# A three-layer graph network: pad rows of the first tile take slots of the last tile

### What does this kernel compute?

```python
def _pna_layer(h, src, dst, Mw, Mb, Uw, Ub, ...):
    msg = jnp.concatenate([h[src], h[dst]], axis=-1) @ Mw.T + Mb
    deg = jax.ops.segment_sum(jnp.ones((msg.shape[0],), msg.dtype), dst, num_segments=N)
    s1 = jax.ops.segment_sum(msg, dst, num_segments=N)
    s2 = jax.ops.segment_sum(msg * msg, dst, num_segments=N)
    mx = jax.ops.segment_max(msg, dst, num_segments=N)
    mn = jax.ops.segment_min(msg, dst, num_segments=N)
    mean = s1 / deg[:, None]
    var = jax.nn.relu(s2 / deg[:, None] - mean * mean)
    std = jnp.sqrt(var + STD_EPS)
    agg = jnp.concatenate([mx, mn, std, var], axis=-1)
    logd = jnp.log(deg + 1.0)[:, None]
    h_neigh = jnp.concatenate([agg, agg * (logd / DELTA), agg * (DELTA / logd)], axis=-1)
    u = jnp.concatenate([h, h_neigh], axis=-1) @ Uw.T + Ub
    ...                                   # batch norm over the nodes, mixing product, leaky ReLU
    return out + h
```

### Which lines change?

The first 75 partitions of tile 0 hold pad rows, which used 8 slots for nothing. Their index entries are now the last 8 slots of the 75 nodes at the end of tile 24. That tile is gathered with 27 slots, so a layer has 406 gathers in place of 414. The sums and extremes that the pad rows of tile 0 arrive at are kept in `base`. In tile 24, they are moved down by 53 partitions: TensorE adds the sums by one more product with a shifted identity, and moves the extremes into PSUM bank 6 by four small products (which also bring the other rows' own extremes), from where VectorE takes them in. The transposed update now uses bank 7 alone in place of banks 6 and 7 in turn. The index load is four DMAs in place of one.

```diff
+    LENT = PLAN[0]
+    PLAN[T - 1] = KW - LENT
...
-        ident = sb("ident", [P, P])
+        wide = sb("wide_ident", [P, LAST + P])
+        ident, shift = wide[:, LAST:], wide[:, 0:P]
...
-            sp.dma_start(index[:, :, :], rank_dram[:, D:RW].bitcast(I32).rearrange("(t p) f -> p t f", p=P))\
-                .then_inc(s_infor, 16)
+            by_rank = rank_dram[:, D:RW].bitcast(I32)
+            sp.dma_start(index[:, 1:T, :], by_rank[P:NP, :].rearrange("(t p) f -> p t f", p=P)).then_inc(s_infor, 16)
+            sp.dma_start(index[0:PADS, 0, 0:LENT], by_rank[NP - PADS:NP, KW - LENT:KW]).then_inc(s_infor, 16)
+            sp.dma_start(index[0:PADS, 0, LENT:], by_rank[0:PADS, LENT:]).then_inc(s_infor, 16)
+            sp.dma_start(index[PADS:P, 0, :], by_rank[PADS:P, :]).then_inc(s_infor, 16)
...
+            g.memset(plan_sb[:, T - 1:T], float(KW)).then_inc(s_plan, 1)
+            pool.wait_ge(s_plan, 1)
+            g.memset(plan_sb[0:PADS, 0:1], 1.0)
+            g.memset(plan_sb[0:LAST, T - 1:T], float(PLAN[T - 1]))
...
-            pool.wait_ge(s_infor, 16)
+            pool.wait_ge(s_infor, 64)
...
+                    if t == T - 1:
+                        pe.wait_ge(lent_sums.sem, lent_sums.at(l, 1))
+                        mm(out_ps, shift[0:PADS, :], base[0:PADS, 0, S1:S2 + 1, :].rearrange("p a d -> p (a d)"),
+                           start=False, stop=False)
+                        pe.wait_ge(lent_extremes.sem, lent_extremes.at(l, 1))
+                        for i, own in ((2, TOP), (3, LOW)):
+                            mm(ps[:, 6, i * D:(i + 1) * D], shift[0:PADS, :], base[0:PADS, 0, own, :],
+                               start=True, stop=False)
+                            ins = mm(ps[:, 6, i * D:(i + 1) * D], ident[0:LAST, :], base[0:LAST, t, own, :],
+                                     start=False, stop=True)
+                        ins.then_inc(lent_moved.sem, 1)
...
-                if t >= 2:
-                    pe.wait_ge(u_copied.sem, u_copied.at(l, t - 1))
-                nc.tensor.transpose(ps[:, 6 + t % 2, 0:D], u_sb[:, t % 2, :], ident[:, :]).then_inc(u_turned.sem, 1)
+                if t >= 1:
+                    pe.wait_ge(u_copied.sem, u_copied.at(l, t))
+                nc.tensor.transpose(ps[:, 7, 0:D], u_sb[:, t % 2, :], ident[:, :]).then_inc(u_turned.sem, 1)
...
+                if t == 0:
+                    f(base[0:PADS, 0, S1:S2 + 1, :], ps[0:PADS, 0, 0:2 * D].rearrange("p (a d) -> p a d", d=D),
+                      ACT.Copy).then_inc(lent_sums.sem, 1)
...
+                    if t == T - 1:
+                        dve.wait_ge(dve_used.sem, dve_used.at(l, n + 1))
+                        dve.wait_ge(lent_moved.sem, lent_moved.at(l, 1))
+                        for i, op in ((0, ALU.max), (1, ALU.min)):
+                            ch.step(TT(acc[:, i, 0, :], acc[:, i, 0, :], ps[:, 6, (2 + i) * D:(3 + i) * D], op))
+                        ch.wait()
...
+                if t == 0:
+                    dve.wait_ge(low_ready.sem, low_ready.at(l, 1))
+                    v.tensor_copy(base[0:PADS, 0, TOP, :], acc[0:PADS, 0, 0, :])
+                    v.tensor_copy(base[0:PADS, 0, LOW, :], acc[0:PADS, 1, 0, :]).then_inc(lent_extremes.sem, 1)
```

More of the change, by code:

```diff
@@ L78, in build @@
     KW = PLAN[T - 1]
+    LENT = PLAN[0]
+    PLAN[T - 1] = KW - LENT
+    assert PADS and PLAN[T - 1] > 0
     STRIDE = 8
@@ L254, in build @@
         s_dst = sem("dst_loaded")
+        s_plan = sem("plan_set")
         s_srcp = sem("src_padded")
@@ L309, in build @@
         pe_used = Signal(sem("groups_summed"), NG)
+        lent_sums = Signal(sem("lent_sums_copied"), 1)
+        lent_extremes = Signal(sem("lent_extremes_copied"), 1)
+        lent_moved = Signal(sem("lent_rows_moved"), 1)
         mean_sq = Signal(sem("squared_means"), T)
@@ L442, in _ @@
             g.memset(ones_d[:, :], 1.0 / D)
-            g.memset(ident[:, :], 0.0)
+            g.memset(wide[:, :], 0.0)
             g.memset(centre[:, :], -1.0 / D)
@@ L449, in _ @@
             g.memset(neg_one[:, :], -1.0)
-            for t in range(T):
+            for t in range(T - 1):
                 g.memset(plan_sb[:, t:t + 1], float(PLAN[t]))
+            g.memset(plan_sb[:, T - 1:T], float(KW)).then_inc(s_plan, 1)
+            pool.wait_ge(s_plan, 1)
+            g.memset(plan_sb[0:PADS, 0:1], 1.0)
+            g.memset(plan_sb[0:LAST, T - 1:T], float(PLAN[T - 1]))
             g.iota(slot_no[:, :, :], [[0, T], [1, KW]], base=0, channel_multiplier=0,
@@ L455, in _ @@
             pool.wait_ge(s_const, 3)
-            g.affine_select(out=ident[:, :], in_=ident[:, :], compare_op=ALU.not_equal, fill=1.0,
-                            base=0, pattern=[[-1, P]], channel_multiplier=1)
+            g.affine_select(out=wide[:, :], in_=wide[:, :], compare_op=ALU.not_equal, fill=1.0,
+                            base=LAST, pattern=[[-1, LAST + P]], channel_multiplier=1)
             g.affine_select(out=centre[:, :], in_=centre[:, :], compare_op=ALU.not_equal, fill=1.0 - 1.0 / D,
@@ L832, in copy_update @@
                 act.wait_ge(u_turned.sem, u_turned.at(l, t + 1))
-                f(uT[:, hot(t)], ps[:, 6 + t % 2, 0:D], ACT.Identity, bias=v_sb[:, 5:6]).then_inc(u_copied.sem, 1)
+                f(uT[:, hot(t)], ps[:, 7, 0:D], ACT.Identity, bias=v_sb[:, 5:6]).then_inc(u_copied.sem, 1)
             def stage_a(l):
@@ L1042, in _ @@
                 dve.sem_inc(s_ready, 1)
-            dve.wait_ge(s_infor, 16)
+            dve.wait_ge(s_infor, 64)
             v.tensor_copy(node_f[:, :], index[:, :, NODE])
```

### Where does the old version spend its time?

The page is one execution under the profiler, slowest core; times in us unless marked ns, Lnnn a source line. Parts: engine busy times, 40 slices in busy tenths (PEclk is TensorE's granted clock), DMA queues, the critical chain, the costliest instruction groups (busy, mean ns, idle before and its releaser), DMA issues.

```text
span 1917.0 us, 14616 instructions
## 1 busy us (share of the span) xinstructions
PE 1282.3 (67%) x4710; PEld 890.2 (46%) x4710; DVE 723.5 (38%) x1705; ACT 315.1 (16%) x805; POOL 1312.6 (68%) x1366
## 2 busy tenths in 40 slices
PE   6526867766766675777667666675767766676665
PEld 5314645544444434554445444443545544444432
DVE  9823433333333253343333333243333333333234
ACT  0214111111110163110010000045110100000025
POOL 2667777777777607777777777705777777777735
PEclk9957998888787888989987888887988898888888
DMA  7354333333333323333333333313333333333310
GB/s 69 74 147 108 99 104 102 102 103 102 102 103 101 89 92 105 102 102 103 103 100 102 102 102 102 102 63 113 103 102 101 103 103 101 103 101 100 103 44 34
DMA packets 89534, 186.77 MB, mean 97 GB/s; under 512 B 32068, under 2 KB 47767, under 8 KB 89455
## 3 DMA queue, kind: packets, MB, share of 16 engines
q0 software_dynamic: 62416, 167.38, 31.3%
q1 hardware_dynamic: 27044, 18.51, 4.6%
HBM read 172.21 MB, written 14.98 MB: 98 GB/s over the span
## 4 chain that ended last, share of the span: by engine, by line
POOL 55%; issue 19%; PE 12%; DMA 5%; DVE 5%; ACT 3%; POOLq 0%; DVEq 0%; SPq 0%; ACTq 0%
POOL G L528 53%; PE ps L656 5%; DMA G<-p_by_rank,index 3%; PE ps L679 2%; DMA G<-p_by_node,index 1%; POOL rows_by_rank L480 1%; PE ps L619 1%; PE ps L721 1%; PE ps L706 1%; DMA x_r<-rows_by_rank 1%; ACT base L797 1%; PE ps L666 0%; PE ps L676 0%; POOL out_h L540 0%; PE ps L719 0%
## 5 line engine op out<-in xcount | busy, mean ns | idle before, releaser
L656 PE MATMUL ps<-G,ident 128*128 128x256 f32 x2484 | 778.1, 466 | 447.8 <-DMA G<-p_by_rank,index 309.0
L528 POOL DMA_INDIRECT G<-p_by_rank,index x828 | 815.4, 985 | 361.8 <-issue 357.2
L656 PEld LDWEIGHTS ps<-G,ident 128*128 128x128 f32 x2484 | 547.3, 231 | 657.5 <-DMA G<-p_by_rank,index 390.2
L528 POOL DMA_INDIRECT G<-p_by_node,index x414 | 408.9, 988 | 132.4 <-issue 122.5
L1104 DVE TENSOR_TENSOR acc<-G 128x512 f32<-128x512 f32 x150 | 97.0, 688 | 508.2 <-DMA G<-p_by_rank,index 325.6
L1115 DVE TENSOR_TENSOR acc<-acc,G 128x512 f32<-128x512 f32 x132 | 91.4, 692 | 420.4 <-DMA G<-p_by_rank,index 285.5
L679 PE MATMUL ps<-w_u_sb,aggT 128*128 128x384 f32 x600 | 208.2, 491 | 0.1
L679 PEld LDWEIGHTS ps<-w_u_sb,aggT 128*128 128x128 f32 x600 | 115.4, 193 | 82.4 <-ACT aggT L821 5.1
L833 ACT ACTIVATE uT<-ps,v_sb 128x128 f32<-128x128 f32 x75 | 27.5, 367 | 498.5 <-PE ps L686 498.5
L1116 DVE TENSOR_TENSOR acc<-acc,G 128x512 f32<-128x512 f32 x132 | 90.4, 685 | 0.0
L652 PE MATMUL ps<-base,ident 128*128 128x256 f32 x150 | 57.4, 472 | 45.9 <-DVEq L1179 45.9
(11 more groups left out here) (187 smaller groups left out, 1033.6 us busy)
## 6 DMA issues: line engine op xcount, KB each, us to landing
G<-p_by_rank,index POOLq DMA_INDIRECT x828, 2.8
G<-p_by_node,index POOLq DMA_INDIRECT x414, 2.8
p_by_rank<-base SPq DMA_DIRECT2D x12, 512.0 KB, 2.9
p_by_node<-G SPq DMA_DIRECT2D x6, 514.0 KB, 4.6
w_u_sb<-in_w_u SPq DMA_DIRECT2D x3, 768.0 KB, 4.1
x_r<-rows_by_rank SPq DMA_DIRECT2D x1, 1600.0 KB, 10.5
windows<-src_pad SPq DMA_DIRECT2D x1, 1118.0 KB, 25.3
index<-rows_by_rank SPq DMA_DIRECT2D x1, 487.5 KB, 4.8
```

Source lines behind the costliest of these rows:

```text
L528: g.indirect_dma_start(G[:, n % R, j, 0:w], None, table, bass.IndirectOffsetOnAxis(ap=index[:, t, k0 + j:k0 + j + 1], axis=0))\
L656: ins = mm(out_ps, ident[:, :], G[:, n % R, k, 0:2 * D], start=False, stop=n in END and k == nk - 1)
```

### How fast was the old version?

| | before |
|---|---|
| median of 3 executions | 1921.04 us (1920.67 to 1922.07) |
| the profiled execution | 1918.69 us, span 1917.0 us |
| TensorE busy (products) | 1282.3 us, 67% |
| VectorE busy | 723.5 us, 38% |
| ScalarE busy | 315.1 us, 16% |
| GpSimd busy | 1312.6 us, 68% |
| mean granted clock of TensorE | 0.852 of full speed |

### What was expected?

GpSimd's gathers were taken to set each layer's pace, with TensorE and VectorE following. From 1921.0 us, less 31 for the gathers removed, plus 1.2 for the index load, it forecast 1891 us, between 1887 and 1896.

### What happened to the run time?

The kernel now needs 1.7% less time.

The changed kernel takes 1888.21 us (median of 8 executions, 1886.98 to 1890.07), the kernel before, on the same chips, 1920.92 us (8 executions, 1920.01 to 1922.07). The ratio is 0.983, with a 95% interval from 0.982 to 0.9841. That is 32.7 us less, where 30 were forecast.

The account below looks back on a forecast made before the run.

Parts of the forecast that it names:

- GpSimd sets the pace, at 1.29 us for each gather: From first to last gather of each layer, GpSimd's 414 gathers fill about 534 us; TensorE and VectorE follow.
- The rival that TensorE or VectorE hold the pace: Follow-up rival, last tile: lighter consumers would save 4 us or more a layer, 1909 us or less; no chance given.
- The end of each window comes 10.3 us earlier: Last tile of each layer: 8 gathers fewer at 1.29 us end the window 10.3 us earlier, 31 us over three layers.
- What is added lies beside the path: Copies after tile 0, products and comparisons at the last tile's head lie mostly beside the path; one transposed bank delays nothing.
- The way to the other side that the prediction named: Last tile: new waits fill the ring, stopping GpSimd 10 us or more a layer; about 1924 us, chance of slower 0.02.
- The index load adds 1.2 us: Kernel start, on the path: three more DMAs in the same queue add about 1.2 us, once.
- The sum, 1891 us: Whole kernel: 1921.0 - 31 + 1.2 = 1891 us, expected between 1887 and 1896.
- the stretches held fixed: After each layer's last gather: what follows stays as it is, with four slots in the last group and the same chain.

### Why was the prediction right?

**The main cause.** The change takes 24 gathers out of a stream that GpSimd issues back to back, and this is what makes the kernel 32.7 us faster (1920.92 to 1888.21). With nothing but the last tile's gathers cut from 35 to 27 a layer (their rows are then missing from the result), the kernel gained 30.9 us on one chip and 32.2 on another, where the changed kernel gained 31.7; with all the added work but no gather saved, it was 2.0 us slower. From first to last gather a layer took 533.7, 532.8 and 532.4 us before and 523.8, 522.4 and 522.3 us after, 30.4 us less in all.

**GpSimd sets the pace, at 1.29 us for each gather: right.** The windows divided by their gathers give 1.29 us before (1598.9 us for 1242) and after (1568.5 for 1218). The rival that TensorE or VectorE hold the pace was tried by itself: with six products and four comparisons less in each layer's last tile and all gathers kept, the time was level with the kernel before (ratio 1.0001, 0.9991 to 1.0011). TensorE has room at either clock that it is granted: in the changed kernel's last tile the four products of a group took 2.00 us at the full granted clock and 3.8 us at half of it, and four gathers take 5.2 us. One window of the prediction was read a little wide: the third was given as 534.5 us, but the first gather there starts at 1307.1 us, not at 1306.0, so it is 532.4 to the start of the last. The term, 8 gathers of 1.29 us in each layer, wasn't hurt by it.

**The end of each window comes 10.3 us earlier: right.** It came 9.9, 10.4 and 10.1 us earlier against its start. The prediction tied it to the last tile, whose last gather releases what follows. That was narrower than need be: with the middle tile cut from 16 to 8 gathers in place of the last, the kernel gained 31.4 us, as much. The stream of gathers has no stops, and in both places it gave back the removed gathers' time.

**What is added lies beside the path: right within what can be measured.** The head of the last tile in the third layer of the changed kernel shows why (timeline: start us, length us, engine, line, operation, idle time before):

```profile
1777.71 0.60 PE L671 MATMUL ps<-base,wide_ident 75*128 75x256 f32 x2
...
1778.15 0.38 PE L675 MATMUL ps<-base,wide_ident 75*128 75x128 f32 x2
1778.46 0.49 PE L677 MATMUL ps<-base,wide_ident 53*128 53x128 f32 x2
...
1779.29 0.48 PE L677 MATMUL ps<-base,wide_ident 53*128 53x128 f32 x2
...
1780.71 2.00 PE L682 MATMUL ps<-G,wide_ident 128*128 128x256 f32 x8 [0.93 <-DMA G<-p_by_rank,index]
...
1790.91 1.03 DVE L1140 TENSOR_TENSOR acc<-acc,G 128x384 f32<-128x384 f32 x2
...
1791.97 0.49 DVE L1147 TENSOR_TENSOR acc<-acc,ps 128x128 f32<-128x128 f32 x2
1792.00 0.95 POOL L543 DMA_INDIRECT G<-p_by_rank,index  x1 [0.31 <-issue]
```

The five added products (each is two passes in the trace) are over at 1779.77 us, and TensorE then still waits 0.93 us for the next group's data. VectorE's two added comparisons at 1791.97 us find the moved extremes ready 12 us after they were made, and the gather that starts beside them takes 0.95 us, as most do. The last gather starts only at 1807.65 us. The way to the other side that the prediction named, a ring that fills and stops GpSimd, did not happen: no gather waited for a consumer by more than the 0.3 us that lie between any two.

**The index load adds 1.2 us: right in sign, too large in the trace.** The prediction took three more issues of about 0.4 us each in the same queue. The kernel before had one load, ahead of another transfer, and its first gather at 128.66 us:

```profile
123.55 0.36 SPq L396 DMA_DIRECT2D index<-rows_by_rank  x1
123.95 2.14 SPq L398 DMA_DIRECT2D x_r<-rows_by_rank  x1
...
128.66 1.00 POOL L528 DMA_INDIRECT G<-p_by_node,index  x1 [6.62 <-DMA index<-rows_by_rank]
```

The four loads of the changed kernel:

```profile
123.97 0.36 SPq L405 DMA_DIRECT2D index<-rows_by_rank  x1
124.37 2.00 SPq L406 DMA_DIRECT2D index<-rows_by_rank  x1
126.42 0.41 SPq L407 DMA_DIRECT2D index<-rows_by_rank  x1
126.87 0.25 SPq L408 DMA_DIRECT2D index<-rows_by_rank  x1
...
129.38 1.00 POOL L543 DMA_INDIRECT G<-p_by_node,index  x1 [7.04 <-DMA index<-rows_by_rank]
```

From the issue of the first load to the first gather it was 5.11 us before and 5.41 us after, so the loads add 0.3 us; by the first gather's own wait (6.62 and 7.04 us) it is 0.4. In the two other traces with four loads, of the additions alone and of the changed kernel on another chip, it was 5.35 and 5.47 us. The issues don't add up, because the three small loads were issued by 127.12 us, while the large one was still under way: before, a load of its size landed 4.8 us after its issue. The 2.00 us of issue for the second load is no new stall, since the transfer in that place took 2.14 us before too. The first gather starts 0.7 us later in all, as the loads themselves were issued 0.4 us later.

**The sum, 1891 us, was 2.8 us too high.** It was the kernel before with -31 us for the gathers and +1.2 for the index load. The measured difference was -32.7 us at first and -31.7 us when the changed kernel was run again beside the kernel before, on another chip. In the two traces, whose spans differ by 31.1 us, the windows of the gathers gave -30.4, the later start of the first gather +0.7, and the stretches outside the windows, which the prediction held fixed, -2.1 between the layers and +0.8 at the end; the remaining 1.6 us of the 32.7 are the difference between one execution and the median. Against the forecast, the gathers gained 0.6 us less, the start cost 0.5 us less, and the stretches held fixed came 1.3 us shorter. The largest single part outside the windows is the stretch between the second and the third layer, 2.6 us shorter after. The windows from the end of a layer's last gather to the next layer's first, twice before and twice after (length, then busy times, then the granted clock):

```profile
663.30:717.20 53.90, 39.78 (x135) 20.50 (x133) 28.15 (x57) 30.90 (x59) 0.03 (x1) 0.91 0.26 84
1250.90:1307.10 56.20, 41.47 (x134) 21.52 (x133) 28.14 (x57) 30.99 (x58) 0.02 (x1) 0.86 0.24 79
```

```profile
654.10:708.50 54.40, 40.54 (x134) 21.33 (x133) 28.14 (x57) 30.40 (x58) 0.07 (x2) 0.91 0.25 82
1231.80:1285.40 53.60, 40.32 (x133) 21.15 (x133) 28.23 (x57) 30.15 (x57) 0.00 (x0) 0.90 0.25 83
```

The three at a granted clock of 0.90 to 0.91 take 53.6 to 54.4 us, the one at 0.86 takes 56.2, with the same instructions. So in these two traces the 2.6 us go with the granted clock. The other traces fit only loosely: with the cut alone the two stretches took 54.0 us at 0.88 and 54.4 us at 0.91. Whether the change has a part in it isn't shown, but it may: in the three traces with 414 gathers a layer the two stretches take 109.9 to 111.6 us together, and in the five with 406, the changed kernel and the cuts alike, 108.0 to 109.4 us. The tail after the last gather goes the other way, 76.4 to 76.6 us against 76.7 to 78.9 us.

### What carries over to other kernels?

When one engine issues a stream of equal items with only the fixed gap between them, its items are the currency: count the items that a change removes, multiply by the stream's window divided by its items (not by the busy time of one). Here it didn't matter whether they went from the last tile or from the middle one. Work that the change moves to other engines costs little as long as their rows still show them waiting for the next item after it, and as long as it doesn't make the items themselves longer, as VectorE's comparisons do here (next section). Padding that every item pays for is worth looking for first: here 75 idle rows of one tile could take what 75 rows of another had left over.

### What did the runs show of the hardware?

A gather's issue on GpSimd is longer when it starts while one of VectorE's comparisons is running. In the kernel before (timeline as above):

```profile
1826.64 0.94 POOL L528 DMA_INDIRECT G<-p_by_rank,index  x1 [0.30 <-issue]
1826.87 0.69 DVE L1115 TENSOR_TENSOR acc<-acc,G 128x512 f32<-128x512 f32 x1 [3.65 <-DMA G<-p_by_rank,index]
...
1827.48 0.69 DVE L1116 TENSOR_TENSOR acc<-acc,G 128x512 f32<-128x512 f32 x1
1827.88 1.10 POOL L528 DMA_INDIRECT G<-p_by_rank,index  x1 [0.30 <-issue]
1829.29 0.95 POOL L528 DMA_INDIRECT G<-p_by_rank,index  x1 [0.31 <-issue]
...
1837.69 0.69 DVE L1116 TENSOR_TENSOR acc<-acc,G 128x512 f32<-128x512 f32 x1
1838.21 0.98 POOL L528 DMA_INDIRECT G<-p_by_rank,index  x1 [0.30 <-issue]
```

The gather that starts at 1827.88 us, while a comparison with both inputs in SBUF is running, takes 1.10 us, the undisturbed ones 0.94 or 0.95 us. How much longer it is goes with how much of the comparison is left: with 0.29 us left it is 0.16 us, with 0.17 us left (at 1838.21) only 0.03. In this trace the 201 gathers that start with 0.2 us or more of such a comparison left are longer by what is left less 0.12 to 0.13 us, up to 0.48 us, as if each were held from 0.12 to 0.13 us after its start to the comparison's end. Two things don't lengthen a gather: a comparison that starts and ends inside it (at 1826.87, the gather takes 0.94 us; 43 such gathers took 945 ns in the mean), and one that takes one of its inputs from PSUM (the two added ones in the changed kernel: the gather that starts at 1792.00 us, as they run, takes 0.95 us; nine gathers in three traces started so, and none took over 946 ns). In the run in which two groups of the last tile had no comparison, all nine gathers beside them took 942 to 947 ns.

Four gathers at 0.95 + 0.30 us are 5.0 us; with 0.16 us more for one of them they are 5.16 us, which is the 1.29 us for each that the windows give and 1.25 us could not explain. By the means of all 1242 gathers (985 to 988 ns, where an undisturbed one takes 946) this costs about 1242 x 0.04 = 50 us of the kernel before, an estimate; no run tried to win it.

The Trainium skill, in "SBUF — State Buffer", section "🔬 SBUF: two separate sides", says that VectorE and GpSimd share a pair of SBUF ports under an exclusive lock, and that a VectorE operation with two SBUF inputs holds it against a GpSimd operation that reads SBUF. The trace agrees where the gather starts second: it is held until about the comparison's end, and an input from PSUM takes the effect away. Where the gather starts first the trace shows no waiting on either side, as the comparison at 1826.87 us took 0.69 us like the others. The lock was not tried by itself here, so this cause is argued and not shown.
